# DLRM tower: two of tile 2's four groups of embedding rows are turned in 32x32 blocks by VectorE

### What does this kernel compute?

```python
# B = 512 rows, 26 lookups of 128 numbers each, 27 vectors with the dense one
e = jnp.stack([tbl_0[ids[:, 0]], ..., tbl_25[ids[:, 25]]], axis=1)
combined = jnp.concatenate([dense[:, None, :], e], axis=1)          # 512 x 27 x 128
inter = jnp.einsum('bnd,bmd->bnm', combined, combined)              # all pairs of vectors
z = jnp.concatenate([dense, inter[:, _TRIU_I, _TRIU_J]], axis=1)    # 128 + 351
h = jnp.concatenate([z, dense], axis=1)
h = jnp.maximum(h @ W_top1 + b_top1, 0.0)                           # 607 -> 512
h = jnp.maximum(h @ W_top2 + b_top2, 0.0)                           # 512 -> 256
y = h @ W_top3                                                      # 256 -> 1
```

### Which lines change?

Groups 1 and 2 of tile 2 no longer pass through TensorE, PSUM and ScalarE. VectorE waits for their gathers and transposes them from `rows` straight into `cols`, 16 instructions for each group: one instruction takes 32 batch rows by 32 features of four slots (32 partitions x 128 elements). VectorE's list has the first group behind the picks of tile 1, a quarter of the second between the two stores of tile 0's layers, and the other three quarters behind the second store. TensorE's list loses the two turns, and has tile 1's dense products ahead of tile 0's third layer; ScalarE's list loses the two stores. The products of tile 2 wait for both flipped groups as well.

```diff
--- before.py
+++ after.py
@@ -54,12 +54,19 @@
 HALF_B = P // 2
 SLOTS = [f + 1 for f in COLD] + [f + 1 for f in HOT] + [0]
 DENSE = NS - 1
+FLIPPED = ((2, 1), (2, 2))
+QUAD = 32
 NG = NCOLD // GS
 
 
 def first_turns(p):
 
     return ((), ((0, 0),), ((0, 1), (0, 2)), ((0, 3), (1, 0)), ((1, 1), (1, 2)))[p]
+
+
+def turn_no(t, g):
+
+    return t * NG + g - len([f for f in FLIPPED if f < (t, g)])
 
 
 def run_columns(g):
@@ -168,6 +175,7 @@
         hot_used = sem("hot_used")
         hot_stored = sem("hot_stored")
         turned = sem("turned")
+        flipped = sem("flipped")
         stored = sem("stored")
         multiplied = sem("multiplied")
         picked_v = sem("picked_v")
@@ -387,10 +395,26 @@
                 nc.vector.tensor_scalar(h2[:, 1, :], h2_sums(1), b2s[:, 1:2], 0.0, ALU.add, ALU.max) \
                     .then_inc(h2_stored_v, 1)
 
+            def flip_group(t, g, quadrants):
+
+                if quadrants[0] == 0:
+                    dve.wait_ge(gathered[t][g], 16 * GS)
+                for a in quadrants:
+                    for c in range(D // QUAD):
+                        src = rows[a * QUAD:(a + 1) * QUAD, t, g * GS:(g + 1) * GS, c * QUAD:(c + 1) * QUAD]
+                        first = t * P + a * QUAD
+                        dst = cols[c * QUAD:(c + 1) * QUAD, first:first + QUAD, g * GS:(g + 1) * GS]
+                        last = nc.vector.transpose(dst.rearrange("p b s -> p s b"), src)
+                if quadrants[-1] == P // QUAD - 1:
+                    last.then_inc(flipped, 1)
+
             pick_tile(0)
             pick_tile(1)
+            flip_group(2, 1, range(4))
             store_h1(0)
+            flip_group(2, 2, range(1))
             store_h2(0)
+            flip_group(2, 2, range(1, 4))
             pick_tile(2)
             store_h1(1)
             store_h2(1)
@@ -406,14 +430,14 @@
         def _(act):
             def store_group(t, g):
 
-                n = t * NG + g
+                n = turn_no(t, g)
                 act.wait_ge(turned, n + 1)
                 nc.scalar.copy(cols[:, t * P:(t + 1) * P, g * GS:(g + 1) * GS],
                                turn_ps[n % 2][:].rearrange("p (s b) -> p b s", s=GS)).then_inc(stored, 1)
 
             def store_half(g):
 
-                n = LAST * NG + g
+                n = turn_no(LAST, g)
                 act.wait_ge(turned, n + 1)
                 first = LAST * P + g // 2 * HALF_B
                 nc.scalar.copy(cols[:, first:first + HALF_B, g % 2 * 2 * GS:(g % 2 + 1) * 2 * GS],
@@ -513,12 +537,10 @@
             store_group(1, 3)
             load_pairs(0, SP_RUNS[0], NRUN)
             pick_tile(1, range(NQ // 2))
-            for g in range(2):
-                store_group(2, g)
+            store_group(2, 0)
             pick_tile(1, range(NQ // 2, NQ))
             store_h1(0)
             store_h2(0)
-            store_group(2, 2)
             store_y(0)
             store_group(2, 3)
             pick_tile(2)
@@ -599,9 +621,11 @@
             def multiply(t, half=None):
 
                 if t < LAST:
-                    pe.wait_ge(stored, (t + 1) * NG)
+                    pe.wait_ge(stored, turn_no(t, NG - 1) + 1)
                 else:
-                    pe.wait_ge(stored, t * NG + 2 * half + 2)
+                    pe.wait_ge(stored, turn_no(t, 2 * half + 1) + 1)
+                if t == FLIPPED[0][0]:
+                    pe.wait_ge(flipped, len(FLIPPED))
                 if t == 0:
                     pe.wait_ge(hot_stored, NP)
                     pe.wait_ge(dense_stored, 1)
@@ -729,15 +753,13 @@
             turn_group(1, 3)
             dense(0)
             multiply(1, 0)
-            for g in range(2):
-                turn_group(2, g)
+            turn_group(2, 0)
             multiply(1, 1)
             layer_1(0)
             layer_2(0)
-            turn_group(2, 2)
+            dense(1)
             layer_3(0)
             turn_group(2, 3)
-            dense(1)
             multiply(2)
             layer_1(1)
             layer_2(1)
```

### Where does the old version spend its time?

One profiled execution on the slowest core, in us unless ns is written; L12 is line 12 of the kernel. 1 busy time (PEld: TensorE's weight loads), 2 busy tenths in 40 slices (PEclk: granted clock), 3 DMA queues, 4 the chain that ended last, 5 costly groups with the idle time before them and its releaser, 6 DMA issues.

```text
span 104.0 us, 2526 instructions
## 1 busy us (share of the span) xinstructions
PE 98.1 (94%) x1019; PEld 84.8 (82%) x1019; DVE 60.6 (58%) x120; ACT 47.7 (46%) x97; POOL 63.7 (61%) x71
## 2 busy tenths in 40 slices
PE   3999999999999999999899899799998999999992
PEld 3998786778888888887899689599996997997980
DVE  5899999999999699980472162108230062051220
ACT  4436729506912995303870492427415244341211
POOL 2777777777777777777777777777777760000000
PEclk9999999999999999999999999999999999999999
DMA  1889999999999983111223322322232111000000
GB/s 40 267 229 272 253 261 242 242 244 258 236 249 189 218 216 100 50 50 50 57 66 83 102 61 67 88 72 57 64 89 79 50 50 32 0 0 6 0 0 1
DMA packets 7394, 12.20 MB, mean 117 GB/s; under 512 B 2448, under 2 KB 3338, under 8 KB 7383
## 3 DMA queue, kind: packets, MB, share of 16 engines
q1 hardware_dynamic: 5233, 7.76, 30.8%
q0 software_dynamic: 2048, 4.20, 15.6%
q10 hardware_dynamic: 102, 0.08, 0.3%
HBM read 11.46 MB, written 0.00 MB: 110 GB/s over the span
## 4 chain that ended last, share of the span: by engine, by line
POOL 45%; PE 23%; issue 15%; DMA 8%; SPq 3%; DVE 3%; ACT 1%; DVEq 0%
POOL rows L268 45%; PE id_ps L623 6%; PE pair_ps L680 5%; PE pair_ps L694 4%; SPq L250 3%; DMA rows<-cold,index 3%; DMA pairs<-gram 3%; DVE gram L212 2%; PE pair_ps L666 2%; DMA index<-ids 2%; PE turn_ps L595 2%; PE pair_ps L638 2%; PE turn_ps L586 1%; PE pair_ps L702 1%; DVE h L387 1%
## 5 line engine op out<-in xcount | busy, mean ns | idle before, releaser
L268 POOL DMA_INDIRECT rows<-cold,index x48 | 47.8, 996 | 15.7 <-issue 14.3
L310 DVE TENSOR_SCALAR hot<-hot_id,row_no 125x1024 fp32r<-125x1024 f32 x40 | 28.5, 756 | 0.1
L558 PE MATMUL pair_ps<-hot,table_hi 125*128 125x512 f32 x80 | 25.5, 403 | 0.0
L558 PE MATMUL pair_ps<-hot,table_lo 125*128 125x512 f32 x80 | 24.7, 392 | 0.0
L212 DVE COPY gram<-id_ps 27x208 f32<-27x208 f32 x32 | 11.6, 364 | 17.6 <-PE id_ps L623 14.7
L558 PEld LDWEIGHTS pair_ps<-hot,table_hi 125*128 125x128 f32 x80 | 14.8, 192 | 4.1 <-DVE hot L310 1.3
L273 POOL DMA_INDIRECT rows<-cold,index x16 | 15.1, 944 | 4.9 <-issue 4.9
L558 PEld LDWEIGHTS pair_ps<-hot,table_lo 125*128 125x128 f32 x80 | 14.9, 188 | 3.2
L623 PE MATMUL id_ps<-cols 128*59 128x52 f32 x512 | 16.1, 218 | 0.8 <-issue 0.3
L623 PEld LDWEIGHTS id_ps<-cols 128*59 128x59 f32 x512 | 15.0, 134 | 2.1 <-issue 0.9
L212 ACT COPY gram<-id_ps 27x208 f32<-27x208 f32 x32 | 10.4, 326 | 10.6 <-PE id_ps L623 5.7
(11 more groups left out here) (46 smaller groups left out, 61.8 us busy)
## 6 DMA issues: line engine op xcount, KB each, us to landing
table<-tbl SPq DMA_DIRECT2D x20, 224.0 KB
rows<-cold,index POOLq DMA_INDIRECT x64, 7.2
w1p<-w_pairs SPq DMA_DIRECT2D x1, 756.0 KB
table<-tbl SPq DMA_DIRECT2D x20, 26.0 KB
w1d<-w_dense SPq DMA_DIRECT2D x1, 512.0 KB, 9.4
w2s<-w SPq DMA_DIRECT2D x1, 512.0 KB
dense_cols<-dense SPq DMA_DIRECT2D x1, 256.0 KB, 8.5
pairs<-gram SPq DMA_DIRECT2D x3, 39.0 KB
```

The lines of the kernel that those rows point to most:

```text
L268: pool.indirect_dma_start(rows[:, t, n, :], None, cold[n // 2], bass.IndirectOffsetOnAxis(index[:, t, n:n + 1], 0)) \
L310: nc.vector.tensor_scalar(hot[:, n % NX, :], hot_id[:, p % 2, :], row_no[:, c:c + 1], None, ALU.is_equal).then_inc(hot_ready, 1)
L558: return nc.tensor.matmul(pair_ps[p % 2][:, n * B:(n + 1) * B], (table_hi[:, p % 2, n, c * D:(c + 1) * D], table_lo[:, p % 2, n, c * D:(c ...
```

### What were the times without the change?

| what | before |
|---|---|
| median of three runs | 106.03 us |
| profiled execution, its own time | 105.8 us |
| its span | 104.0 us |
| granted TensorE clock, mean | 1.0 |
| TensorE busy | 98.1 us (94%) |
| VectorE busy | 60.6 us (58%) |
| ScalarE busy | 47.7 us (46%) |
| GpSimd busy | 63.7 us (61%) |
| chain that ended last: GpSimd's gathers (L268) | 45% |

### Faster or slower?

Run time went up by 7.6%.

| | before | after |
|---|---|---|
| median | 106.88 us (4 runs) | 115.02 us (4 runs, 113.25 to 115.81) |
| profiled execution, its own time | 105.8 us | 113.25 us |
| its span | 104.0 us | 111.4 us |
| granted TensorE clock, mean | 1.0 | 0.969 |
| TensorE busy | 98.1 us | 99.8 us |

The change is slower: ratio 1.076, 95% interval 1.059 to 1.093.

The account below looks back on a forecast made before the run. Gathers bind the kernel where the change acts; VectorE's transposes then start tile 2's products about 1.7 us later: 106.0 + 1.7 = 107.7 us, put at 107.8 for TensorE's clock. Range 105.8 to 109.6 us.

Parts of the forecast that it names:

- The mechanism: Start of tile 2's products: relief of TensorE and ScalarE gains nothing, VectorE's transposes delay it about 1.7 us, the end likewise.
- the floor: Tile 2's fourth group: its last rows land at 67.46 us, its store ends near 68.8, so products can't begin noticeably earlier.
- TensorE's and ScalarE's relief: Two turns of 0.66 us and two stores of 0.59 us leave, all ahead of the landing, where TensorE only waits longer.
- TensorE is busy almost without a gap: From the start of tile 2's products to the end, so the end moves by what that start moves.
- the price of one transpose: On VectorE, 128 elements for each partition: estimated at 0.27 us each, 8.6 us for all 32.
- the forecast start (70.7 us): Tile 2's products, behind VectorE's last twelve transposes ending at 70.7 us: about 1.7 us later than before.
- The dearer price that I had named: VectorE's transposes at 0.3 us each: they end near 71.7 us, and the time is 108.8 us.
- The start of VectorE: VectorE free for the transposes at 62.04 us, perhaps at 61.1 us with TensorE relieved of a turn.
- TensorE's clock: TensorE's wait of two microseconds might cost some of its clock: 107.8 us put in place of 107.7.
- The way to the other side: VectorE's transposes at 0.2 us each without semaphores end by 68.8 us under the fourth group's store; time stays at 105.9 us.

### Why was the prediction wrong?

**The main cause.** The change made the kernel slower by 7.6% because VectorE's 32 transposes, one after the other on one engine, hold up tile 2's products by 7.5 us. VectorE is busy with them and two short stores from 61.95 to 76.36 us, with one wait of 0.68 us; the products begin at 76.45 us instead of 68.99; and the profiled span grows by the same, from 104.0 to 111.4 us. With the transposes alone left out (their slots zeroed early), everything else as changed, the kernel took 105.89 us (0.988 of the kernel before, interval 0.978 to 0.997).

**The mechanism was right in the main.** The prediction said that the gathers set the floor for tile 2's products at about 69 us, that TensorE's and ScalarE's relief would gain nothing, that VectorE's list would set the start instead, and that the end would move by what the start moves. The run without transposes confirms the floor (68.61 us). In five of the six kernels profiled the time from that start to the end stays between 35.0 and 35.6 us; in the sixth, whose products ran in part at a lower clock, it is 36.6. The reason given, that TensorE is busy almost without a gap from there on, was too plain: in the traces before and after, the chain leads from these products through VectorE's picks and the DMAs of the pairs to tile 2's first layer, which begins 11.48 us behind them before and 11.47 us after.

**The step that failed: the price of one transpose.** I estimated 0.27 us from copies and additions of VectorE; it is 0.387 us, with 0.013 us to the next. Over 32 that is 12.8 us instead of 8.6, and these 4.2 us are most of the 5.75 us by which the forecast start (70.7 us) fell short. The dearer price that I had named, 0.3 us and a time of 108.8 us, was too low as well. Two things went wrong. First, the kernel's own rows already showed two additions of 128 elements in 0.61 us, and I went below their 0.305 us apiece without a reason; at 0.305 the sum would have been 1.1 us longer. Nor is 0.305 the price of one: each of the two is 0.346 us long, and the second begins about 0.08 us before the first ends, which the transposes do not do. Second, a transpose into columns 128 bytes apart is dearer than either half of it: written densely it took 0.302 us, a plain copy with the strided write 0.297 us, both together 0.387 us. Why the two together cost more stays open.

The Trainium skill, "VectorE: DVE Perf Modes", section "The TRN2 errata", has VectorE pay a fixed extra latency for each instruction that reads SBUF, so that many small tiles pay it each time. The runs agree that there is a fixed part: 16 transposes of 256 elements took 9.7 us and 32 of 128 elements 12.4 us, which by a straight line through the two makes about 0.165 us for each instruction; but the larger part, 0.222 us for 128 elements, is not fixed, so that wider instructions saved VectorE only 2.7 us.

**The start of VectorE: 0.85 us.** I let VectorE be free at 61.1 us because TensorE had one turn fewer ahead of tile 1's last products. It began at 61.95 us. The last quarter of those products began at 60.17 us beside 60.19 before, held in both traces by VectorE's picks, which stood until 59.36 and 59.38 us. Before:

```profile
59.38 1.51 DVE L212 COPY gram<-id_ps 27x208 f32<-27x208 f32 x4 [2.10 <-remote]
60.19 1.07 PE L623 MATMUL id_ps<-cols 128*59 128x52 f32 x32 [0.23 <-DVE gram L212]
```

After:

```profile
59.36 1.51 DVE L220 COPY gram<-id_ps 27x208 f32<-27x208 f32 x4 [2.25 <-remote]
60.17 1.08 PE L647 MATMUL id_ps<-cols 128*59 128x52 f32 x32 [0.26 <-DVE gram L220]
```

Work was taken off an engine that was not the one waited for. What the picks themselves stood for, the trace does not say beyond "remote".

**TensorE's clock: a wait of 0.68 us.** I had named a wait of TensorE of two microseconds that might cost some of its clock, and put about 0.1 us on it. It idled 4.05 us, not two, because the store of the first layer stood behind sixteen transposes; its granted clock was 0.5 (1.2 GHz) from about 68.4 to 75.2 us. In the profile that looks like the culprit, and it is not: with the idle times filled by idle products the clock stayed at 1.0, and the products of tile 2 began only 0.53 us earlier (75.92 us; the kernel took 1.062 of the time before, interval 1.051 to 1.074). TensorE's slower pieces ran while VectorE was transposing anyway; only the second layer's store waited for them.

**The sum.** 70.7 + 4.2 (transposes) + 0.85 (later start) + 0.68 (wait for the slower sums) = 76.4 us, and 76.45 was measured.

**The way to the other side** that I named, transposes of 0.2 us each without semaphores between them and a time unchanged, was far off: the transposes follow each other with 0.01 us between and do not overlap. The Trainium skill, "VectorE: DVE Perf Modes", section "The DRAIN you can't avoid", has the next operation wait until the pipe is empty, with or without a semaphore, and adds that one which is not held starts earlier. The trace shows both: 16 transposes without a semaphore among them took 6.42 us, 0.40 us each, while the two additions of the first layer's store, 0.346 us each, took 0.61 us together.

### What carries over to other kernels?

When work moves from two engines to a third, ask first which event sets the start of what comes next; if it is neither of the two, the relief is worth nothing and the third engine's whole list becomes the new bound. For an instruction that the trace lacks, start from the nearest row of the same size, look whether its neighbours overlap, and ask what the new one adds (a reshape, a strided write); 32 times a small error is a large one. A fallen clock is a cost only where its work is on the chain: keep the engine busy in one run and see what comes back.

### What did the hardware show that I had not expected?

- Transposing and writing with a stride are each about as cheap as an ordinary copy (302 and 297 ns for 32 partitions x 128 elements of fp32; copies of 126 or 128 elements out of PSUM took 281 to 292 ns in the changed kernel); together they take 387 ns.
- In that form elements cost 1.73 ns each (222 ns for a further 128), so doubling the size of an instruction lowers the price of an element only from 3.0 to 2.4 ns.
- A fall of TensorE's clock to half cost about 0.5 us in the changed kernel, where it came during a wait, and stretched the products from 3.92 to 5.24 us in the profiled execution of the kernel with half as many, larger transposes, where it came just as the wait was over.
- VectorE's instructions do not all keep the same distance: the additions of a layer's store overlap by about 0.08 us, the transposes stand 0.01 us apart. What decides it was not tested.
